# Four-block diffusion transformer, one core: attention with two scaled fp16 parts on two 64-row tiles, in units of half a head

### What does this kernel compute?

```python
# self-attention of L2 (L3 alike); cross-attentions take k and v from the 1601 tokens of the context
x_norm = modulate(_ln(x), shift_a, scale_a)
qkv = x_norm @ W_qkv + b_qkv                    # q, k, v: (1, 16 heads, 2048, 16)
attn_w = jax.nn.softmax(jnp.einsum('bhqd,bhkd->bhqk', q, k) * scale, axis=-1)
attn_out = jnp.einsum('bhqk,bhkd->bhqd', attn_w, v)
x = x + gate_a[:, None] * (attn_out @ W_proj + b_proj)
```

### What was edited?

Queries and keys are scaled by powers of two, taken from a bound on their size that is worked out on the chip, and split into two fp16 parts. Three products of parts stand for one float32 product, 16 rows each: 49 rows with the mask for a maximum, 51 with the two rows of the maximum for a score. Both fit in 64 rows, and are held twice, at partitions 0 and 64. A job is half a head: 1024 queries, of which 512 lie at each place. The two 512-column score matmuls of a job and key tile go to rows 0 to 50 and 64 to 114, and consecutive maximum chunks alternate between the two places. The maximum chunks have the sizes and the number of before; each is one bank of the ring of three, read and freed by itself. A plan made ahead of time in Python sets their order, 16 chunks more than a job ahead. The weighted sums are formed for two key tiles at a time, 256 columns to each of the four column tiles. The parts stay in SBUF, and heads are loaded from there by 18 DMAs; the split stage is gone, its first half is in the lead of the attention and its second half (blocks of heads 8 to 15) inside the main loop, through the ring. The bias of the values is added after the attention. The loops over heads are unrolled.

```diff
--- before.py
+++ after.py
-MASKED = -3.0e38
+MASKED = -60000.0
+LN_MAX = 16.0
+TARGET = 2048.0
+BIG = 32768.0
...
-def split_projections(nc, g, name, jobs_in, w, bias, group, part, stored):
...
+def plan(NT, JOBS, CHUNKS, late, first_piece, leading):
+    AHEAD = 16
+    groups = []
+    count = {"order": 0, "incs": 0, "chunk": 0, "turn": 0}
+    held = {bank: (None, False) for bank in range(3)}
+    def add(kind, job, at, n, bank):
+        late_kind = kind == "late"
+        if not late_kind:
+            count["incs"] += n
+        after, after_act = held[bank]
+        groups.append(Group(kind, job, at, n, bank, None if late_kind else count["order"], count["incs"], after, after_act))
+        if late_kind:
+            held[bank] = (at, True)
+        else:
+            held[bank] = (count["order"], False)
+            count["order"] += 1
+        return len(groups) - 1
+    due, late_due = [], list(late)
+    def step(aux):
+        bank = count["turn"]
+        count["turn"] = (bank + 1) % 3
+        if aux:
+            kind, job, at = aux.pop(0)
+            return add(kind, job, at, 1, bank)
+        job, at = divmod(count["chunk"], CHUNKS)
+        i = add("chunk", job, at, 1, bank)
+        count["chunk"] += 1
+        if at + 1 == CHUNKS:
+            due.append([len(groups) + 5, ("max", job, 0)])
+        return i
...
+    want = CHUNKS + AHEAD
+    waiting = []
+    while count["chunk"] < want:
+        waiting += ready()
+        lead.append(("group", step(waiting)))
+        if pieces:
+            lead.append(("piece", pieces.pop(0)))
...
+    for j in range(JOBS):
+        places = [(kt, x) for kt in range(NT) for x in ((0, 1) if kt % 2 or kt == NT - 1 else (0,))]
+        for i, (kt, x) in enumerate(places):
+            found = []
+            if (kt, x) == (4, 0) and j:
+                waiting.append(("out", j - 1, 0))
+            if (kt, x) == (6, 0) and j and late_due:
+                waiting.append(("late", j, late_due.pop(0)))
+            goal = min(total, CHUNKS * (j + 1) + AHEAD + CHUNKS * (i + 1) // len(places))
+            while count["chunk"] < goal:
+                waiting += ready()
+                found.append(step(waiting))
+            waiting += ready()
+            if count["chunk"] >= total:
+                if kt >= 8:
+                    waiting += [d[1] for d in due]
+                    due.clear()
+                while waiting:
+                    found.append(step(waiting))
+            slots[j, kt, x] = found
...
-    PARTS = 96
-    MASKROW, ONEROWS = 96, 97
-    ROWS = ONEROWS + 3
-    RING = 3
...
+    PAIRS = -(-NT // 2)
+    JOBS = 2 * NH
+    QROWS = TOK // 2
+    CH = 4
+    WIDE = -(-n // CH)
+    chunk0 = [min(c * WIDE, n - WIDE) for c in range(CH)]
+    CHUNKS = CH * QROWS // P
+    MASKROW, LOWROWS, MROWS, ROWS = 32, 33, 49, 51
+    TILE2 = 64
+    pieces = [("block", i) for i in range(HALF)] + [("value", t) for t in range(NT)] + [("block", i) for i in range(HALF, 2 * HALF)]
+    LEADING = HALF + NT
...
+        def load_keys(sp, h):
+            of = slice(h % 8 * DH, (h % 8 + 1) * DH)
+            for o in (0, TILE2):
+                sp.dma_start(b.k[o:o + DH, h % 2, 0:n], part[of, h // 8, 0, 0, 0:n]).then_inc(k_in[h % 2], 16)
+                sp.dma_start(b.k[o + DH:o + 2 * DH, h % 2, 0:n], part[of, h // 8, 0, 0, 0:n]).then_inc(k_in[h % 2], 16)
+                sp.dma_start(b.k[o + LOWROWS:o + MROWS, h % 2, 0:n], part[of, h // 8, 0, 1, 0:n]).then_inc(k_in[h % 2], 16)
...
+        def load_queries(sp, h, half):
+            of = slice(h % 8 * DH, (h % 8 + 1) * DH)
+            to = slice(half * BANK, (half + 1) * BANK)
+            for o, c0 in ((0, half * QROWS), (TILE2, half * QROWS + BANK)):
+                sp.dma_start(b.q[o:o + DH, h % 2, to], part[of, h // 8, 1, 0, c0:c0 + BANK]).then_inc(q_in[h % 2][half], 16)
+                sp.dma_start(b.q[o + DH:o + 2 * DH, h % 2, to], part[of, h // 8, 1, 1, c0:c0 + BANK]).then_inc(q_in[h % 2][half], 16)
+                sp.dma_start(b.q[o + LOWROWS:o + MROWS, h % 2, to], part[of, h // 8, 1, 0, c0:c0 + BANK]).then_inc(q_in[h % 2][half], 16)
...
+            for j in range(JOBS):
+                max_rows(sp, j)
+                if j % 2 == 0 and j and j // 2 + 1 < NH:
+                    h = j // 2 + 1
+                    if h == 8:
+                        sp.wait_ge(s.hi, 2 * HALF - EARLY)
+                        sp.wait_ge(s.lo, 2 * HALF - EARLY)
+                    sp.wait_ge(s.scores, 2 * NT * 2 * (h - 1))
+                    load_keys(sp, h)
+                    load_queries(sp, h, 0)
+                    load_queries(sp, h, 1)
...
+            def ring_group(gr):
+                if gr.after is not None:
+                    pe.wait_ge(s.evac if gr.after_act else s.ring_out, gr.after + 1)
+                if gr.kind == "chunk":
+                    h, half = gr.job // 2, gr.job % 2
+                    if gr.at == 0:
+                        pe.wait_ge(k_in[h % 2], LOAD * (h // 2 + 1))
+                        pe.wait_ge(q_in[h % 2][half], LOAD * (h // 2 + 1))
+                    for i in range(gr.count):
+                        p, u = divmod(gr.at + i, 2)
+                        t, c = divmod(p, CH)
+                        o = TILE2 * u
+                        nc.tensor.matmul(b.ring[:, gr.bank + i, 0:WIDE], b.q[o:o + MROWS, h % 2, half * BANK + t * P:half * BANK + (t + 1) * P],
+                                         b.k[o:o + MROWS, h % 2, chunk0[c]:chunk0[c] + WIDE], start=True, stop=True).then_inc(s.ring_in, 1)
...
-                mm = nc.tensor.matmul(b.s[0:rows, half, c, :], b.k[0:ROWS, r, kt * P:kt * P + rows],
-                                      b.q[0:ROWS, r, (2 * half + c) * BANK:(2 * half + c + 1) * BANK],
+            def score(j, kt):
+                h, half, unit = j // 2, j % 2, j * NT + kt
+                rows = tiles[kt][1]
+                if kt == 0:
+                    pe.wait_ge(s.m_in, 32 * (j + 1))
+                if unit >= 2:
+                    pe.wait_ge(s.probs, unit - 1)
+                for c, o in enumerate((0, TILE2)):
+                    nc.tensor.matmul(b.s[0:rows, unit % 2, c, :], b.k[o:o + ROWS, h % 2, kt * P:kt * P + rows],
+                                     b.q[o:o + ROWS, h % 2, half * BANK:(half + 1) * BANK], start=True, stop=True).then_inc(s.scores, 1)
+            def weigh(j, pr):
+                h, last = j // 2, min(2 * pr + 2, NT)
+                pe.wait_ge(s.probs, j * NT + last)
+                if pr == 0:
+                    pe.wait_ge(s.v_in, h + 1)
+                    if j:
+                        pe.wait_ge(s.acc_out, j)
+                for kt in range(2 * pr, last):
+                    rows = tiles[kt][1]
+                    for i in range(4):
+                        mm = nc.tensor.matmul(b.acc[32 * i:32 * i + 2 * DH, 0:2 * P], b.v[0:rows, h % 2, kt, :],
+                                              b.p[0:rows, (j * PAIRS + pr) % 2, kt % 2, i // 2, i % 2 * 2 * P:(i % 2 + 1) * 2 * P],
+                                              start=(kt == 0), stop=(kt == NT - 1))
+                mm.then_inc(s.pv, 1)
...
+            for j in range(JOBS):
+                if j == 0:
+                    pe.wait_ge(s.evac, LEADING)
+                for kt in range(NT):
+                    score(j, kt)
+                    for i in slots[j, kt, 0]:
+                        ring_group(groups[i])
+                    if kt % 2 or kt == NT - 1:
+                        pr = kt // 2
+                        if pr:
+                            weigh(j, pr - 1)
+                        elif j:
+                            weigh(j - 1, PAIRS - 1)
+                        for i in slots[j, kt, 1]:
+                            ring_group(groups[i])
+            weigh(JOBS - 1, PAIRS - 1)
...
+            nc.scalar.activation(wabs, w[:, 0:2], ACT.Abs).then_inc(s.wabs, 1)
+            act.wait_ge(s.step, 10)
...
+                    unit, pair = j * NT + kt, j * PAIRS + kt // 2
+                    rows = tiles[kt][1]
+                    act.wait_ge(s.scores, 2 * (unit + 1))
+                    if pair >= 2:
+                        act.wait_ge(s.pv, pair - 1)
+                    nc.scalar.activation(b.p[0:rows, pair % 2, kt % 2, :, :], b.s[0:rows, unit % 2, :, :],
+                                         ACT.Exp, scale=b.alpha[0:rows, 2:3]).then_inc(s.probs, 1)
+                    if kt == 1 and j:
+                        copy_acc(j - 1)
+                    if (j, kt) in behind:
+                        evacuate(behind[j, kt])
...
+            nc.vector.tensor_reduce(b.v8[:, 0:2], b.rows[:, :, :], AX.X, ALU.max).then_inc(s.step, 1)
+            dve.wait_ge(s.step, 2)
+            nc.vector.tensor_scalar(b.v8[:, 0:2], b.v8[:, 0:2], 1e-15, 1e15, ALU.max, ALU.min).then_inc(s.step, 1)
+            dve.wait_ge(s.step, 3)
```

(133 more changed lines are left out.)

618 lines of the change are left out of this document (233 added, 385 removed).

### What did one profiled run look like?

The page is one execution under the profiler, slowest core; times in us unless marked ns, Lnnn a source line. Parts: engine busy times, 40 slices in busy tenths (PEclk is TensorE's granted clock), DMA queues, the critical chain, the costliest instruction groups (busy, mean ns, idle before and its releaser), DMA issues. The chain is left out here.

```text
span 4910.5 us, 75153 instructions
## 1 busy us (share of the span) xinstructions
PE 4651.7 (95%) x23542; PEld 1852.1 (38%) x23542; DVE 3503.6 (71%) x7086; ACT 2634.4 (54%) x3072; POOL 113.4 (2%) x165
## 2 busy tenths in 40 slices
PE   6999998999989999998999999999999998999999
PEld 3333335546553333333333334633322333333335
DVE  6888873430059898984888884289888957888861
ACT  3566672211135666675566665246666664666661
POOL 1000000000010000000000000010000001000000
PEclk9999998999999999998999999989999998999999
DMA  3000001010010000001100001010000001000000
GB/s 112 13 18 18 18 13 36 1 51 0 1 64 24 21 15 21 18 11 43 37 18 18 19 17 32 21 61 21 18 17 21 14 14 64 20 19 19 20 19 18
DMA packets 67788, 123.15 MB, mean 25 GB/s; under 512 B 22668, under 2 KB 40536, under 8 KB 67420
## 3 DMA queue, kind: packets, MB, share of 16 engines
q1 hardware_dynamic: 67420, 118.57, 7.3%
HBM read 86.07 MB, written 31.50 MB: 24 GB/s over the span
## 5 line engine op out<-in xcount | busy, mean ns | idle before, releaser
L865 DVE TENSOR_REDUCE L3sat_mx<-L3sat_ring 128x1 f32<-128x512 f32 x1024 | 666.3, 688 | 75.6 <-PE L3sat_ring L684 73.9
L865 DVE TENSOR_REDUCE L2sat_mx<-L2sat_ring 128x1 f32<-128x512 f32 x1024 | 666.3, 688 | 73.1 <-PE L2sat_ring L684 71.4
L803 ACT ACTIVATE L3sat_p<-L3sat_s 128x1024 f32<-128x1024 f32 x512 | 497.6, 1021 | 220.1 <-PE L3sat_s L652 218.8
L803 ACT ACTIVATE L2sat_p<-L2sat_s 128x1024 f32<-128x1024 f32 x512 | 497.6, 1021 | 218.9 <-PE L2sat_s L652 217.6
L865 DVE TENSOR_REDUCE L3cat_mx<-L3cat_ring 128x1 f32<-128x401 f32 (+1 forms) x1024 | 538.2, 569 | 92.1 <-PE L3cat_ring L684 86.0
L865 DVE TENSOR_REDUCE L2cat_mx<-L2cat_ring 128x1 f32<-128x401 f32 (+1 forms) x1024 | 537.4, 569 | 81.4 <-PE L2cat_ring L684 68.2
L865 DVE TENSOR_REDUCE L0at_mx<-L0at_ring 128x1 f32<-128x401 f32 (+1 forms) x1024 | 537.3, 569 | 79.4 <-PE L0at_ring L684 66.0
L803 ACT ACTIVATE L2cat_p<-L2cat_s 128x1024 f32<-128x1024 f32 (+1 forms) x416 | 405.0, 1021 | 203.9 <-PE L2cat_s L652 202.8
L803 ACT ACTIVATE L3cat_p<-L3cat_s 128x1024 f32<-128x1024 f32 (+1 forms) x416 | 405.1, 1021 | 202.3 <-PE L3cat_s L652 200.6
L803 ACT ACTIVATE L0at_p<-L0at_s 128x1024 f32<-128x1024 f32 (+1 forms) x416 | 404.9, 1021 | 196.5 <-PE L0at_s L652 195.1
L684 PE MATMUL L3sat_ring<-L3sat_k,L3sat_q 97*128 97x512 bf16 x1024 | 353.2, 388 | 7.0 <-DMA L3sat_k<-k_scr 7.0
(11 more groups left out here) (485 smaller groups left out, 5274.8 us busy)
## 6 DMA issues: line engine op xcount, KB each, us to landing
L_w<-in_L_xcond_e_w SPq DMA_DIRECT2D x3, 1536.0 KB, 12.8
q_scr<-L_part SPq DMA_DIRECT2D x2, 1536.0 KB, 7.7
L0at_q<-q_scr SPq DMA_DIRECT2D x16, 192.0 KB
k_scr<-L2s_part SPq DMA_DIRECT2D x2, 1536.0 KB, 10.5
q_scr<-L2s_part SPq DMA_DIRECT2D x2, 1536.0 KB, 8.4
L2sat_q<-q_scr SPq DMA_DIRECT2D x16, 192.0 KB
L2sat_k<-k_scr SPq DMA_DIRECT2D x16, 192.0 KB
q_scr<-L2c_part SPq DMA_DIRECT2D x2, 1536.0 KB, 7.5
```

The costliest lines, as they stand in the source:

```text
L803: nc.scalar.activation(b.p[0:rows, buffer(r, kt), half, :].rearrange("p (c n) -> p c n", c=2), b.s[0:rows, half, :, :], ACT.Exp, scale=SCA ...
L865: nc.vector.tensor_reduce(b.mx[:, 0 if u < AHEAD else 1, t, u % CH:u % CH + 1], b.ring[:, bank, 0:cs], AX.X, ALU.max).then_inc(s.ring_out, 1)
```

### How fast was the old version?

| | |
|---|---|
| Time, median of 3 runs (lowest to highest) | 4911.58 us (4911.17 to 4911.94) |
| Span of the profiled execution | 4910.5 us |
| TensorE busy | 4651.7 us (95%), 23542 matmuls |
| VectorE busy | 3503.6 us (71%) |
| ScalarE busy | 2634.4 us (54%) |
| GpSimd busy | 113.4 us (2%) |
| DMA | 123.15 MB, mean 25 GB/s |

### What was predicted before the run?

TensorE and VectorE were both taken as nearly full in the attentions, with VectorE the limit after the change. Two self-attentions (110 us) and three cross-attentions (216) give 326, less 35 is 290: predicted 4620 us, range 4500 to 4780.

### Faster or slower?

Run time went down by 4.3%.

| | before | after |
|---|---|---|
| Time, median | 4911.38 us (4 runs) | 4697.77 us (4 runs, 4695.26 to 4699.27) |
| Ratio to before | | 0.9565 (95% interval 0.9551 to 0.9579) |
| Span of the profiled execution | 4910.5 us | 4693.5 us |
| TensorE, VectorE, ScalarE busy | 4651.7, 3503.6, 2634.4 us | 4255.8, 3406.7, 2762.5 us |
| DMA | 123.15 MB | 78.49 MB |

A forecast was written before the change was run, and what follows sets the result against it.

The forecast's parts named there:

- TensorE and VectorE were both nearly full, the two tiles take work from TensorE, so VectorE becomes the limit: Steady self-attention: TensorE busy 627 and VectorE 576 of 635 us; paired matmuls relieve TensorE, the 1024 reductions stay, VectorE limits.
- The self-attention's reductions take 725 us instead of 744: Each self-attention: reductions 667 us, 32 half-head ends 38, idle 3% 20; together 725 against 744, 19 less.
- The first reduction comes 16 us earlier, the end is 20 us shorter (self); 30 for both in a cross-attention: Attention ends: self start 38.5 to 22 us, end 48 to 28; cross-attention 30 us less at both ends.
- The cross-attention's reductions shrink by 42 us, to 592, with 3% of idle time, 17 us: Each cross-attention: 537 us of reductions plus 38 and 17 make 592 against 634, 42 us less.
- 35 us taken back for late projection blocks and head loads: Main loops: 35 us deducted for late projection blocks in the three-bank ring and head loads that come just in time.
- Slower if TensorE loses its clock, or if the tiles don't overlap: TensorE's matmuls: lost clock, or no overlap and draining switches; a third of steady time at half clock, about 5100 us; slower 0.09.
- the cross-attention's term: Three cross-attentions: 42 us less in reductions plus 30 at both ends, 72 each, 216 us in all.

### Why was the prediction right on direction and range, and too high in its gain?

The main cause of the 214 us: in all five attentions VectorE gets its first maxima earlier, and the end in which it has no reductions left is shorter; together that is 141 of the 217 us between the two profiled executions. In the two self-attentions TensorE moreover holds VectorE back less, because two score or two maximum matmuls run at once on two 64-row tiles (71 us). The reductions of the cross-attentions, which were to give most, became 9 us longer.

- *TensorE and VectorE were both nearly full, the two tiles take work from TensorE, so VectorE becomes the limit.* Right for the self-attentions: VectorE is busy 96% of the steady part, and a head takes 43.4 us on average instead of 46.7. With the same matmuls forced onto one tile, and the clock kept up by contracting over 115 rows, the kernel took 4838.5 us, 141 more than the changed one, and the reductions of a self-attention took 769 us, more than the 744 before the change. So without two tiles at once the self-attentions' 71 us are not only lost, they turn into a loss.
- *The self-attention's reductions take 725 us instead of 744: 667 of reductions, 38 of small operations at the ends of the half heads, 20 of idle time.* They took 709. The sum came out near by luck, for its terms missed both ways: VectorE spent 646 us in reductions and 12 in the small operations, and was not busy for 51.5 us (709.4 - 657.9).
- *The first reduction comes 16 us earlier, the end is 20 us shorter (self); 30 for both in a cross-attention.* Measured 12.5 and 19.3 in L2, and 22 to 28. Right in direction and nearly in size, but not in its working: two half heads at 16 us each are 32 us and not the 48 that they stood for, and one and a half are 24, not 28. After the last reduction the traces show 42 exponentials left for ScalarE before the change, which is 2.6 half heads of 16, and 24 after it, which is 1.5; 24 x 1.11 = 27 us is the end. That the smaller job makes it short, and the missing split stage the start, is read from the two traces; no run went back on either. With the maxima only 8 instead of 16 matmuls ahead 20 exponentials were left and the end was 2.2 us shorter, but the maxima came too late for the scores, and the kernel took 5056 us, part of it by a lower clock (0.90 on average).
- *The cross-attention's reductions shrink by 42 us, to 592, with 3% of idle time, 17 us.* This step failed; it was the large one, 3 x 42 = 126 us of the sum, and the measured stretches are 9 us longer in all. From the first to the last reduction of L2's cross-attention VectorE was not busy for 635.2 - 539.2 = 96 us where 17 had been put. Some 15 us of that lie in the first 24 us, where the maxima come between the projections of the values, and 14 go with the late projection blocks (621 us without them). Most of the rest is behind the weighted sums: TensorE's program has one block of eight sum matmuls, 1.0 us, between two maximum matmuls. The three banks of the ring hold 3 x 0.51 = 1.5 us of reductions in a cross-attention and 3 x 0.63 = 1.9 us in a self-attention; from one maximum matmul before the block to the reduction of the next one's result pass 1.66 us. So the narrow reductions run dry behind most blocks and the wide ones don't. With one maximum matmul moved into the middle of each block, the same work took 4580.3 us, 117 less, and the reductions of a cross-attention 603 us instead of 635; some three tenths of that gain go with a clock that no longer dips. TensorE had been taken for harmless because its total work fell below VectorE's; what counted was the longest stretch of that work in front of a shallow ring.
- *35 us taken back for late projection blocks and head loads.* Without the late blocks the kernel took 4637 us: they alone cost 61 us, 1.5 us each. Of the head loads the trace shows 8.7 us in which TensorE waits for the first queries at the start of L2's self-attention, and no wait in its steady part.
- *Slower if TensorE loses its clock, or if the tiles don't overlap.* Neither came about: the mean granted clock is 0.958, against 0.965 before, and the tiles overlap (the 1024 score matmuls keep TensorE busy 224 us instead of 306). But the first was nearer than the 5100 us named for it. With all matmuls on one tile of 51 rows the clock stood at 0.50 through most of each cross-attention, and the kernel took 5749 to 6283 us.

In the sum, 2 x 55 + 3 x 72 - 35 = 291 was forecast. In the profiled executions 135 us came from the self-attentions where 110 had been put, 69 from the cross-attentions where 216 had been put (both with the cost of the late blocks in them), and 13 from outside of both. The time lay in the stated range because the misses partly cancel and the range was wide; the cross-attention's term decides.

### What carries over to other kernels?

When one engine feeds another through a ring of buffers, compare the longest block that the feeder does between two fills with what the ring holds in the consumer's time, for each shape: the mean load of the feeder does not show it. Here moving one fill into the middle of the block was worth 117 us, and taking the late projection blocks away 61. A smaller unit of work can shorten the end of every stage, but the result that a unit hands on (here 4.6 us from split to DMA) must still arrive before its successor starts. A contraction of half the rows is worth its price where the other half of the array works at the same time: without that, a self-attention's reductions took longer here than before the change (769 us against 744). Its gain is to be checked with the granted clock in view.

### What was not expected of the hardware?

- TensorE's granted clock fell to 0.50 (1.2 GHz) for 600 us and more while the engine was busy 100% of the time, with 49- and 51-row matmuls on one tile. With the same order of instructions at 113 and 115 rows it was 1.00 in the steady windows, with two tiles of 49 and 51 rows 0.97 to 1.00, and 0.98 to 0.99 in the kernel before with 97 and 100 rows. What exactly makes the difference is open: the run with 115 rows also had other values in the array, and the self-attention of the one-tile run stood at 1.00 (busy 399.89 of 400 us). The Trainium skill (TensorE: Matmul & The Clock Gate, Part 1: The HAM clock gate) says that a monitor sets the clock by how busy the engine has been; the window of the one-tile run, 600.00 of 600 us busy at 0.50, does not agree with that if busy is read as the profile shows it, with matmuls in flight.
- Two matmuls on the two row tiles do run at once. The Trainium skill (TensorEngine Tiling (Array Packing), Key Properties) says that different tiles can execute matmuls in parallel; the traces agree: the 1024 score matmuls of L2's self-attention kept TensorE busy 224 us against 306 before (both 512 columns wide), and forcing one tile cost 141 us.
- The exponential of 128x1024 took 1113 ns instead of 1021, in all 512 of a self-attention. Its scale is now read from a tile instead of being a constant; no run isolates that. The Trainium skill (ScalarE: Activation LUTs, What ACT_TABLE_LOAD costs) says that each operand of one value per partition adds about 93 ns; the difference of 92 ns here agrees.
